# Loading the second block of x as its buffers come free, in a transformer layer on eight cores

**Profile.** The page is one execution under the profiler, slowest core; times in us unless marked ns, Lnnn a source line. Parts: engine busy times, 40 slices in busy tenths (PEclk is TensorE's granted clock), DMA queues, the critical chain, the costliest instruction groups (busy, mean ns, idle before and its releaser), DMA issues.

```text
span 1723.7 us, 29795 instructions; the slowest of 8 cores (1709.8 to 1723.7 us)
## 1 busy us (share of the span) xinstructions
PE 1503.0 (87%) x11671; PEld 519.4 (30%) x11880; DVE 1122.3 (65%) x2128; ACT 1411.8 (82%) x1391; POOL 155.2 (9%) x233
## 2 busy tenths in 40 slices
PE   1469969999897999968899999999999999999974
PEld 0234423333232333312233233332322333222342
DVE  2798858887655556587288638637735745665586
ACT  1567859999999999998878998999898899899422
POOL 1101010000000000110021101001000100110001
PEclk9789989999999999969999999999999999999987
DMA  8764255553322221992545634534543442462012
GB/s 166 137 132 104 83 174 135 129 132 86 126 68 80 78 88 60 199 228 78 173 114 184 147 101 145 141 102 138 138 115 105 127 156 86 131 170 87 7 38 86
DMA packets 165047, 205.73 MB, mean 119 GB/s; under 512 B 109488, under 2 KB 118704, under 8 KB 164912
## 3 DMA queue, kind: packets, MB, share of 16 engines
q1 hardware_dynamic: 144736, 141.61, 31.6%
q0 software_dynamic: 20176, 62.20, 13.2%
HBM read 142.23 MB, written 49.28 MB: 111 GB/s over the span
## 4 chain that ended last, share of the span: by engine, by line
PE 72%; ACT 14%; DVE 5%; DMA 4%; issue 3%; SPq 0%; POOL 0%; DVEq 0%; another core or an unknown queue 0%; POOLq 0%; ACTq 0%
PE p_fil L517 27%; PE psc L893 15%; PE p_att L924 13%; ACT pt L909 9%; PE psc L517 5%; PE p_den L932 5%; DMA xn_fm<-xn_tm 2%; PE p_den L517 1%; PE p_att L517 1%; ACT w L741 1%; ACT bh L738 1%; ACT bh L701 1%; PE p_fil L771 1%; DMA s_k<-w 1%; DMA c_att<-s_att 1%
## 5 line engine op out<-in xcount | busy, mean ns | idle before, releaser
L909 ACT ACTIVATE pt<-psc 128x1024 bf16<-128x1024 f32 x1024 | 1019.8, 1030 | 138.8 <-PE psc L897 121.6
L893 PE MATMUL psc<-qsl,ksl 64*128 64x512 bf16 x1024 | 401.0, 394 | 50.8 <-ACT pt L909 35.6
L897 PE MATMUL psc<-qsl,ksl 64*128 64x512 bf16 x1024 | 402.1, 395 | 0.0
L924 PE MATMUL p_att<-pt,vsl 128*32 128x512 bf16 x4096 | 323.7, 393 | 28.5 <-ACT pt L909 21.2
L893 PEld LDWEIGHTS psc<-qsl,ksl 64*128 64x128 bf16 x1024 | 94.3, 93 | 470.7 <-issue 470.5
L932 PE MATMUL p_den<-pt,ones_bf 128*32 128x512 bf16 x2048 | 205.1, 389 | 0.0
L517 PE MATMUL p_fil<-xn_fm,w 128*128 128x512 bf16 x732 | 188.6, 390 | 5.1 <-issue 4.4
L517 PE MATMUL p_fil<-c_xk,w 128*128 128x512 bf16 (+1 forms) x433 | 114.0, 378 | 19.8 <-DVE c_xk L1239 12.6
L995 DVE CAST dsb<-p_den 128x512 bf16<-128x512 f32 x64 | 44.0, 688 | 123.3 <-PE p_den L932 123.0
L1113 POOL TENSOR_TENSOR c_sm<-c_sm,cst 128x1 f32<-128x1 f32 x96 | 65.0, 677 | 641.3 <-DVE c_sm L1111 619.6
L517 PE MATMUL p_fil<-w,c_ka 128*128 128x512 bf16 x374 | 104.4, 380 | 8.0 <-ACT pt L909 3.5
(11 more groups left out here) (182 smaller groups left out, 1880.4 us busy)
## 6 DMA issues: line engine op xcount, KB each, us to landing
ksl<-s_k SPq DMA_DIRECT2D x63, 512.0 KB, 4.6
vsl<-s_v SPq DMA_DIRECT2D x63, 512.0 KB, 5.1
xa<-x SPq DMA_DIRECT2D x32, 512.0 KB, 5.6
c_x<-x SPq DMA_DIRECT2D x32, 512.0 KB, 7.2
out<-c_x POOLq DMA_DIRECT2D x32, 512.0 KB, 3.2
s_k<-w POOLq DMA_DIRECT2D x8, 1024.0 KB, 5.4
s_v<-v_st POOLq DMA_DIRECT2D x16, 512.0 KB, 4.5
s_q<-w POOLq DMA_DIRECT2D x8, 1024.0 KB, 5.2
```

The lines of the kernel that those rows point to most:

```text
L893: T(lambda t: t.matmul(reg[:, 0:512], ksl[sl][0:64, c * 128:(c + 1) * 128], qsl[sl][0:64, :], start=True, stop=True, skip_group_check=True ...
L897: tok = T(lambda t: t.matmul(reg[:, 512:1024], ksl[sl][64:128, c * 128:(c + 1) * 128], qsl[sl][64:128, :], start=True, stop=True, skip_gro ...
L909: B["exp"][g] = S(lambda s: s.activation(pt[g % NPT][:], psc[g % 2][:], AF.Exp, scale=0.125), [B["q"][g], B["pvg"].get(g - NPT, A["pt_free ...
L924: T(lambda t, c=c, g=g, k=k: t.matmul(p_att[k * 32:(k + 1) * 32, :], vsl[sl][:, c * 128 + k * 32:c * 128 + (k + 1) * 32], pt[g % NPT][:, ( ...
```

**Old kernel.**

- median time: 1722.55 us (1722.21 to 1722.62)
- profiled execution, its time and span: 1725.26 us, 1723.7 us on core 6
- spans of the cores: 1709.8 to 1723.7 us
- PE / ACT / DVE busy share of the span: 87% / 82% / 65%
- DMA, mean: 119 GB/s
- chain that ended last, by engine: PE 72%, ACT 14%, DVE 5%, DMA 4%

**Task.**

```python
def poincare_fully_connected(x, z, r, c):
    lam = 2.0 / (1.0 - c * jnp.sum(x * x, axis=-1, keepdims=True))
    z_norm = jnp.maximum(jnp.linalg.norm(z, axis=0), EPS)
    inner = x @ (z / z_norm)
    v = 2.0 * z_norm * jnp.arcsinh(lam * inner * jnp.cosh(2 * r) - (lam - 1.0) * jnp.sinh(2 * r))  # c = 1
    w = jnp.sinh(v)
    return w / (1.0 + jnp.sqrt(1.0 + c * jnp.sum(w * w, axis=-1, keepdims=True)))

x = x + layernorm(attention(layernorm(x)))   # 16 heads of 64; Q, K by the layer above; V = x @ w_v.T + b_v
x = x + layernorm(ffn(layernorm(x)))         # sigmoid(xr @ W_r.T) * (relu(xk @ W_k.T)**2 @ W_v.T)
```

**Change tried.** The load of tile 4, the first of the second block, no longer waits on the chip for the key weights, and the generator no longer waits for them in modelled time before it puts that load out. A load now waits only for its buffer, one of three, to be free.

```diff
@@ load_xa @@
         lnA["xtok"][n] = dma("y", lambda y: y.dma_start(
             out=xa[i][:], in_=x_in[s, b * QB + tt * 128:
                                    b * QB + (tt + 1) * 128, :]),
-            "xa%d" % i, [A["xa_free"][i], W["zk"] if n == 4 else None],
+            "xa%d" % i, [A["xa_free"][i]],
             lnA["at"] - p.now + 1.0)
@@ x_loads @@
             while lnA["done"] < n - 2:
                 yield 0.2
-            if n == 4:
-                while "zk" not in W:
-                    yield 0.2
-                yield p.till(W["zk"])
             load_xa(n)
             yield 0.0
```

**Predicted.** The second block of x was taken to bound the serial start. The second key projection would start 8 to 10 us earlier, with about 6.5 us reaching the end: 1716.0 us, range 1707.5 to 1724.0 us.

**Outcome.** The kernel now needs 1.5% more time.

The change made the kernel slower. The median went from 1722.59 us to 1750.72 us (1746.76 to 1753.45); the ratio of the times is 1.0152, with a 95% interval of 1.0134 to 1.0170, which is 26 us. Where the text turns a ratio into microseconds, it multiplies what is above 1 by 1722.6 us.

The account below looks back on a forecast made before the run.

Parts of the forecast that it names:

- What bounds the start: First 5% of the span: the second block of x, its late statistics and transposes meeting wvT; second key projection starts at 77.81 us.
- Tiles 4 to 7 come early: Start: tile 4 loaded from about 18 us, tiles 5 to 7 from about 31; squares and first evictions put off some 3 us.
- What the loads of x beside the key weights give back: Start: loads of x (0.5 MB each) beside the key weights, together with the transposes, give back 1 to 2 us.
- wvT is then put out ... at about 44 us ... and the last transposes follow it: Start: wvT behind tile 7's GpSimd step, landing some 6 us earlier; second projection at 68 to 70 us, 8 to 10 earlier.
- Some 6.5 us of this reach the end: From start to kernel end: of the second projection's 8 to 10 us gain, about 6.5 us shorten the kernel.
- The attention behind it is started, not shortened: Behind the start: the attention is only started by this stretch, given as why about 6.5 us reach the end.
- The way to the other side that I named: Start: squares wait for tile 7, DMA crowded, key norms and query weights 8 us later, near 1730 us; slower by over 0.2%: 0.13.

**Why the prediction was wrong.**

I forecast 1716.0 us, faster, and the kernel took 1750.7 us. The main cause: the diff took away a wait in the modelled time by which the program's order is built, and that moved three 2 MB loads of weights to places where they run beside transposing DMAs that the critical path waits for. With those three loads moved to the same places in the old kernel, and nothing else changed, it took 1747.75 us, 1.36% more than the old kernel, against 1.52% for the change. The place of zq, the query weights, alone cost 10.7 us, and those of wkT and wfT, weights of the feed-forward layer, 7.9 and 5.3. What the change was to bring, the second block 11 us earlier, was there once zq was held back, and in the new order of the other engines the way to the attention was 13 us longer: those two nearly cancel, and the collisions are left as the loss.

Point by point:

- **What bounds the start: right.** The second key projection waited for the transposes of x's second block, and still does.
- **Tiles 4 to 7 come early: right.** Tile 4 was loaded at 17.6 us (18 forecast), the next ones from 30.4 us (31 forecast), and the statistics came ahead of the squares of the key weights. The first evictions were put off from 51.4 to 55.4 us, 4 us for the 3 forecast. What the loads of x beside the key weights give back was put at 1 to 2 us; the first key projection started at 38.9 us in the mean of the cores instead of 35.0, so it was some 4.
- **"wvT is then put out ... at about 44 us ... and the last transposes follow it": this step failed.** wvT, the value weights, went out at 40.9 us, behind the GpSimd step of tile 6, and zq stood behind that of tile 7, 4.3 us later; I had given zq no place or cost of its own, only "in the same chain". Between the two loads GpSimd's order had three normalisation steps before and has one after. The model waits until wvT should have landed before it puts zq out, but on the chip no semaphore does: nothing holds that load but its place in the order. With two loads in flight the last transpose took 26.8 us, and the second projection started at 77.9 us, not at 68 to 70. Where zq was held until wvT had landed, it started at 64.3 us in the mean of six cores out of eight, against 75.7 in the old kernel's mean and 77.0 in the new one's.
- **"Some 6.5 us of this reach the end": failed too, and would have failed without the collision.** On those six cores, with the second projection 11 us earlier than in the old kernel, the attention still started at 226.2 us, against 224.7 us. The way from the one to the other is 162 us in the new order and 149 us in the old. The new order puts the first block's tail (its logarithms and exponentials) behind the second block's evictions on VectorE, and ScalarE, which was busy with that tail from 60 us on, gets to it at 95 us on the slowest core. That this is what eats the gain is argued from the traces and not shown; no run moved it back.
- **"The attention behind it is started, not shortened": this step failed as well.** It took everything behind the start as unchanged, so the sum has no term for it, and that was the larger oversight. The diff reorders the whole program. At the handover, 600 us later, wkT's load got ahead of an attention block's transpose, and wfT's load closer to the feed-forward layer's first ones. By the single moves in the old kernel 13 of 24 us lie there, 7.9 for wkT and 5.3 for wfT. In the new kernel with zq held until wvT had landed, the six cores whose attention started 1.5 us later than in the old one still ended 13 us later, at 1729.7 us for 1716.7.
- **The way to the other side that I named, with 1730 us, was near and too small.** It had the transposes crowded by loads of x, and the query weights late. The transposes were crowded, but by the query weights themselves, which came too early. That its figure lay nearer to the measured one is luck.

The semaphore wait that the diff also removed had no part: with that wait alone taken from the old kernel, and the modelled wait kept, the ratio was 1.0002 (0.9991 to 1.0012).

What stays open: the 3 us between the three moved loads and the change itself, which lie within the two intervals; the place of wrT's load, a fourth one that the change also put behind other stores, at 717.9 us instead of 703.5, and that no run moved; how much of the handover's loss comes through the granted clock, which from 740 to 800 us was 0.77 in the old kernel, 0.64 in the new one and 0.73 with the three loads moved; and whether wkT's load can be put back in the new order, as moving it behind the stores there only met a key block's store, which then stood 19.4 us in the chain instead of 6.8.

The Trainium skill, on the page "DMA: Bandwidth & Descriptors", section "Issuing engines are not separate DMA queues", says that DMAs started by the sync engine and by GpSimd end up on the same 16 DMA engines and interleave. The trace agrees: a transpose on the sync engine's queue took 26.8 us beside two loads from GpSimd's, against 4.9 us in the median.

**What to carry to other kernels.**

Where the order of instructions comes from a model of time, a wait in that model is part of the schedule of the whole program, and taking one away must be read as a new order on every engine: compare the places of the large transfers in it, also far behind the diff. A large load costs not by its bytes alone but by what it runs beside; before moving one, look at which short transfer on the critical path will be in flight with it. And to learn what a reordering costs, put its single moves into the old kernel one at a time; undoing one in the new kernel can trade one collision for another.

**What the runs showed of the hardware.**

A transposing DMA of 128 x 1024 in bf16 took 3.0 us at best and 4.9 us in the median; beside wvT's load it took 11.7 us, and beside wvT's and zq's 21.0 us (zq moved in the old kernel) and 26.8 us (the new kernel). Loads of x of 0.5 MB were in flight in all three cases. One of half the size, the attention's, took 4.2 us in the median of the new kernel and 13.9 us beside wkT's load. The loads were slowed less in proportion: wvT took 20.7 us in the old kernel and 21.2 us in the new one, and zq, of the same size, 17.2 us with no transpose or load of x beside it and 32.0 us with wvT and the transposes beside it. So the short transfer grew to over five times its median, and the long ones to less than twice.

The Trainium skill's page "DMA: Bandwidth & Descriptors", section "Rules for kernel authors", says that a transpose next to ordinary DMAs needs nothing. That concerns correct data; in time, the transpose next to them took 22 us above the median here.

The same program let a transpose slip past a load on some cores and not on others: with zq held until wvT had landed, the attention started at 225.4 to 227.1 us on six cores and at 239.8 and 242.9 us on two, by whether the transpose of tile 5 had landed before 50 us or only at 60. A fraction of a microsecond went with it: on the six cores this transpose was issued within 0.1 us of wvT's load and took 6.5 to 9.3 us, on the two it was issued 0.37 and 0.41 us behind it and took 18.4 us or more. As the slowest core sets the time, such a narrow escape is worth little until all eight cores have it.
